# Second stage of a four-layer kernel: other order of work on VectorE and ScalarE, row statistics from half the columns

### What does this kernel compute?

```python
z = x_flat @ ternary_quant(W_syn).T + b_syn
k = max(1, int(N * (1.0 - TARGET_SPARSITY)))
topv, _ = jax.lax.top_k(z, k)
thresh = topv[:, -1:]
hidden = jnp.where(z >= thresh, jax.nn.relu(z), 0.0)
out = hidden @ ternary_quant(W_out).T + b_out
return layernorm(x + out, gamma, beta)
...
x = x + _L0_ffn_ref(_layernorm(x, axis=-1), ...)
```

### Which lines change?

`ZSTAT` is half of `ZB`: the row statistics `bn_stats` are taken of z banks 0 and 1 only, and their aggregate follows bank 1. `check` is split into `mark_bad` (the two flags) and `repair` (flag read, branch, release of h). On VectorE the tile's list becomes residual, first norm part, mask and flags, step 2, repair, scaled tokens, step 3, residual sum, z banks 0 and 1, step 4, z bank 2, last norm part, z bank 3. On ScalarE, counts 3 and 4 each come ahead of the copies of the transposed hidden tile. Not shown: the queue engine's holds now increase the same unused semaphore `passed` as VectorE's.

```diff
@@ -945,6 +945,7 @@
     x2_t = x2.rearrange("b s d -> (b s) d").rearrange("(t p) d -> t p d", p=P)
     UP = 1024.0
     ZB = N // 512
+    ZSTAT = ZB // 2
     WCH = 4
     CW = NC_ * D // WCH
     assert CW == N and WCH == DC
@@ -969,7 +970,7 @@
         hi, lo = sb("hi", [P, DC, P], F16), sb("lo", [P, DC, P], F16)
 
         z = [w_raw[:, k * N:(k + 1) * N] for k in range(2)]
-        zstats, zmv, zsd = sb("zstats", [P, ZB, 6]), sb("zmv", [P, 2]), sb("zsd", [P, 1])
+        zstats, zmv, zsd = sb("zstats", [P, ZSTAT, 6]), sb("zmv", [P, 2]), sb("zsd", [P, 1])
         step_w, nt, sgn = sb("step_w", [P, 1]), sb("nt", [P, 1]), sb("sgn", [P, N], BF16)
         nv, vsum, sgn_v = sb("nv", [P, 1]), sb("vsum", [P, 1]), sb("sgn_v", [P, N], BF16)
         esum, off = sb("esum", [P, 1]), sb("off", [P, 1])
@@ -1158,10 +1159,11 @@
                 evaluate(t, k, 2)
                 if more_ln:
                     ln_root(t + 2)
+                evaluate(t, k, 3)
                 if prev:
                     evict_hidden(t - 1, 0)
                     evict_hidden(t - 1, 1)
-                evaluate(t, k, 3)
+                evaluate(t, k, 4)
                 if more_ln:
                     high_half(t + 2)
                 if prev:
@@ -1169,7 +1171,6 @@
                     evict_hidden(t - 1, 3)
                 if prev2:
                     y_root(t - 2)
-                evaluate(t, k, 4)
                 evaluate(t, k, 5)
                 if more_z:
                     z_root(t + 1)
@@ -1239,10 +1240,12 @@
                 dve.wait_ge(z_full, t * ZB + (n + 1))
                 nc.vector.scalar_tensor_tensor(z[k][:, n * 512:(n + 1) * 512], zb[n][:], z_scale[:], syn_b[:, n * 512:(n + 1) * 512],
                                                ALU.mult, ALU.add).then_inc(z_free, 1)
+                if n >= ZSTAT:
+                    return
                 dve.wait_ge(z_free, t * ZB + (n + 1))
                 nc.vector.bn_stats(zstats[:, n, :], z[k][:, n * 512:(n + 1) * 512]).then_inc(zst_set, 1)
-                if n == ZB - 1:
-                    hold(dve, zst_set, t * ZB + ZB, passed)
+                if n == ZSTAT - 1:
+                    hold(dve, zst_set, t * ZSTAT + ZSTAT, passed)
                     nc.vector.bn_aggr(zmv[:], zstats[:]).then_inc(zmv_set, 1)
 
             def first_try(t):
@@ -1284,12 +1287,14 @@
                 if more_z:
                     next_try(t + 1, 1)
 
-            def check(t, k):
-
+            def mark_bad(t):
 
                 dve.wait_ge(v_set, t + 1)
                 nc.vector.tensor_scalar(bad[:, 0:1], vsum[:], float(2 * TOPK - 2 - N), None, ALU.is_lt).then_inc(bad_set, 1)
                 nc.vector.tensor_scalar(bad[:, 1:2], vsum[:], float(2 * TOPK - N), None, ALU.is_gt).then_inc(bad_set, 1)
+
+            def repair(t, k):
+
                 dve.wait_ge(bad_full, t + 1)
                 nc.vector.tensor_copy(flag[:], tb[0][0:1, 0:1]).then_inc(flag_set, 1)
                 hold(dve, flag_set, t * 3 + 3, passed)
@@ -1356,27 +1361,27 @@
             low_half(1)
 
             def tile(t, k, prev, prev2, more_z, more_ln):
-                if prev:
-                    hide(t - 1, 1 - k)
+                if prev2:
+                    residual(t - 2)
                 if more_ln:
                     norm_first(t + 2)
                 if prev:
-                    check(t - 1, 1 - k)
-                if more_z:
-                    evict_z(t + 1, 1 - k, 0)
+                    hide(t - 1, 1 - k)
+                    mark_bad(t - 1)
                 next_try(t, 2)
-                if prev2:
-                    residual(t - 2)
+                if prev:
+                    repair(t - 1, 1 - k)
                 if more_ln:
                     norm_rest(t + 2)
-                if more_z:
-                    evict_z(t + 1, 1 - k, 1)
                 next_try(t, 3)
                 if prev2:
                     post_first(t - 2)
                 if more_z:
+                    evict_z(t + 1, 1 - k, 0)
+                    evict_z(t + 1, 1 - k, 1)
+                next_try(t, 4)
+                if more_z:
                     evict_z(t + 1, 1 - k, 2)
-                next_try(t, 4)
                 if prev2:
                     post_rest(t - 2)
                 if more_z:
@@ -1390,10 +1395,11 @@
             next_try(0, 0)
             next_try(0, 1)
             tiles(dve, tile)
+            residual(TILES - 2)
             hide(TILES - 1, 0)
-            residual(TILES - 2)
+            mark_bad(TILES - 1)
+            repair(TILES - 1, 0)
             post_first(TILES - 2)
-            check(TILES - 1, 0)
             post_rest(TILES - 2)
             residual(TILES - 1)
             post_first(TILES - 1)
```

More of the change, by code:

```diff
@@ L992, in phase_b @@
         x_ld, r_ld, y_st = sem("x_ld"), sem("r_ld"), sem("y_st")
-        passed, passed_sp = sem("passed"), sem("passed_sp")
+        passed = sem("passed")
         ln_a, mv_set, std_set, xn_set, xT_full, hi_set, lo_set = (sem(n) for n in (
@@ L1038, in finish @@
             def finish(t, last):
-                hold(sp, yo_set, t + 2, passed_sp)
+                hold(sp, yo_set, t + 2, passed)
                 sp.dma_start(one(x2_t, t), yo[:]).then_inc(y_st, 16)
@@ L1046, in tile @@
                 if more_ln:
-                    hold(sp, xn_set, t + 2, passed_sp)
+                    hold(sp, xn_set, t + 2, passed)
                     sp.dma_start(x_in[:], one(x1_t, t + 2)).then_inc(x_ld, 16)
```

### Where does the old version spend its time?

The page is one execution under the profiler, slowest core; times in us unless marked ns, Lnnn a source line. Parts: engine busy times, 40 slices in busy tenths (PEclk is TensorE's granted clock), DMA queues, the critical chain, the costliest instruction groups (busy, mean ns, idle before and its releaser), DMA issues. The chain is left out here.

```text
span 4351.8 us, 62583 instructions
## 1 busy us (share of the span) xinstructions
PE 4085.3 (94%) x19148; PEld 2238.1 (51%) x19148; DVE 2515.8 (58%) x6162; ACT 1878.9 (43%) x4055; POOL 312.9 (7%) x225
## 2 busy tenths in 40 slices
PE   7999999999999999999994999996699999999998
PEld 3555555555555555555552444443455555555554
DVE  3644635536356264462635788885566666666665
ACT  2423424324244242432424666764354555554554
POOL 0000000000000000000001112112300000000000
PEclk9999999999999999999996999998899999999998
DMA  5103121031120311313003000001301111101110
GB/s 150 50 30 91 42 81 55 31 104 36 64 79 21 106 44 37 85 43 90 32 6 114 25 29 32 33 29 62 123 28 34 36 34 36 34 28 35 36 34 10
DMA packets 150608, 224.98 MB, mean 52 GB/s; under 512 B 8522, under 2 KB 77770, under 8 KB 149761
## 3 DMA queue, kind: packets, MB, share of 16 engines
q1 hardware_dynamic: 150401, 222.43, 16.7%
HBM read 178.96 MB, written 43.45 MB: 51 GB/s over the span
## 5 line engine op out<-in xcount | busy, mean ns | idle before, releaser
L1459 PE MATMUL b_o<-b_w_out,b_hT 128*128 128x512 f32 x800 | 350.6, 596 | 20.6 <-DVE b_y L1331 20.6
L796 PE MATMUL a_pj<-a_xT,a_wqo 128*128 128x400 f32 x1024 | 360.9, 505 | 6.5 <-issue 5.8
L832 PE MATMUL a_pj<-a_wv,a_cT 128*121 128x512 f32 x768 | 360.8, 592 | 0.0
L832 PE MATMUL a_pj<-a_wk,a_cT 128*121 128x512 f32 x768 | 354.3, 596 | 0.9 <-DVE a_cT L517 0.9
L2145 PE MATMUL c_pj<-c_wvT,c_cT 128*121 128x512 f32 x768 | 352.2, 595 | 0.0
L900 PE MATMUL a_pj<-a_qo,a_wqo 128*128 128x400 f32 x1024 | 350.0, 500 | 0.7 <-DVE a_qo L601 0.7
L2142 PE MATMUL c_pj<-c_cT,c_wkT 128*128 128x361 f32 x1024 | 344.0, 474 | 0.0
L1137 ACT ACTIVATE b_sgn<-b_w_raw,b_nt 128x2048 bf16<-128x2048 f32 x150 | 299.9, 1999 | 51.7 <-DVE b_nt L1264 34.4
L356 ACT ACTIVATE a_qo<-a_pj,a_bqw,a_qw 128x400 f32<-128x400 f32 x128 | 87.6, 685 | 501.4 <-PE a_pj L796 501.4
L1783 ACT ACTIVATE c_p<-c_p,c_low 100x361 f32<-100x361 f32 x512 | 301.6, 592 | 5.7 <-DVE c_low L2023 5.3
L342 ACT COPY a_pT<-a_tb 121x384 f32<-121x384 f32 x256 | 122.5, 479 | 412.9 <-PE a_tb L876 411.4
(11 more groups left out here) (260 smaller groups left out, 6310.7 us busy)
## 6 DMA issues: line engine op xcount, KB each, us to landing
a_wqo<-in_L_xattn_Wq_dram SPq DMA_DIRECT2D x32, 1024.0 KB, 5.1
a_wqo<-in_L_xattn_Wo_dram SPq DMA_DIRECT2D x32, 1024.0 KB, 5.3
ctxT<-a_cT SPq DMA_DIRECT2D x32, 726.0 KB, 3.9
c_cT<-ctxT SPq DMA_DIRECT2D x32, 726.0 KB, 4.8
a_c_in<-in_ctx_dram SPq DMA_DIRECT2D x32, 484.0 KB
c_f_in<-in_L_ffn_factors_dram SPq DMA_DIRECT2D x8, 1024.0 KB, 5.6
a_c_in<-in_ctx_dram SPq DMA_DIRECT2D x32, 238.0 KB
a_x_in<-in_x_dram SPq DMA_DIRECT2D x8, 800.0 KB
```

The lines of the kernel that those rows point to most:

```text
L796: last = nc.tensor.matmul(pj_bank(part, u)[:, 0:GT], wq_set(h // 4)[:, c, h % 4 * HD:(h % 4 + 1) * HD], xT[:, c, :], start=c == 0, stop=c ...
L832: last = nc.tensor.matmul(out, cT[:, jn % 2, c, e * EW:(e + 1) * EW], w[:, c, :], start=c == 0, stop=c == DC - 1)
L1459: mm = nc.tensor.matmul(ob[:], hT[:, m, :], w_out[:, m, :], start=m == 0, stop=m == NC_ - 1)
```

### How fast was the old version?

| | before |
|---|---|
| time, median of 3 runs | 4351.81 us (4347.69 to 4357.06) |
| time of the profiled execution | 4353.57 us |
| its span | 4351.8 us |
| mean granted TensorE clock | 0.979 |
| busy, TensorE / VectorE / ScalarE / GpSimd | 94% / 58% / 43% / 7% |
| HBM traffic over the span | 51 GB/s |

### What did the forecast say?

TensorE, busy 92.52 of 100 us, was taken as the bound. 22 tiles times 1.9 us of waits is 42 us, a little of it left, plus about 1 us at the stage's end: 4351.8 less 41 is 4311 us, range 4299 to 4330.

### Faster or slower?

The edit saved 1.3% of the run time.

| | before | after |
|---|---|---|
| time, median | 4352.12 us (4347.69 to 4357.06, 4 runs) | 4295.37 us (4293.94 to 4301.11, 4 runs) |
| ratio, 95% interval | | 0.9869 (0.9856 to 0.9883) |
| span of the profiled execution | 4351.8 us | 4299.3 us |
| mean granted clock | 0.979 | 0.979 |
| one steady tile (mean of 21 distances between flag counts on TensorE) | 25.44 us | 23.10 us |

The kernel is 1.3% faster, 56.8 us by the medians and 52.5 us by the two profiled executions. The time, 4295.4 us, lies under the range that was given. The "steady tile" of the last row is (2956.32 - 2421.99) / 21 before and (2905.69 - 2420.55) / 21 after: the starts of the second and of the 23rd row-count matmul pair of the stage, 21 tiles apart. By the medians the gain is larger since the profiled execution of the kernel after, 4301.11 us, was the slowest of its four.

What follows compares the result with a forecast made beforehand.

Steps and rivals of the forecast that it cites:

- The main cause: In each tile TensorE waits twice for VectorE, 1.07 us for scaled tokens and 0.83 us for the residual sum's bank.
- the size of the waits: TensorE's two idle waits per tile, 1.9 us together, would vanish in 22 tiles: 42 us, a little left as small waits.
- about 23.5 us as the shortest a tile could be: TensorE's floor per tile, from a 25.43 us tile whose idle time is nearly all the 1.9 us of waits.
- the stage's end: At the end of the stage the change was to gain about 1 us more.
- The two removed statistics: Two statistics of 0.695 us leave VectorE, 1.4 us per tile; its own round falls below TensorE's.
- ScalarE's order: ScalarE's reordered copies of the transposed hidden tile still come well before the 14.00 us output product needs them.
- VectorE's wait of 0.94 us for ScalarE ahead of step 4: This VectorE wait should vanish, as the two evictions now cover it.
- the bad-row flags some 0.6 us later: The 0.612 us residual now precedes the mask, so flags come about 0.6 us later on VectorE; nothing steady charged.
- The repair branch: Half-column statistics make one row miss its window; repair on VectorE costs some 140 us, total about 4450 us; slower 0.07.

### Why the prediction fell short

**The main cause was named rightly.** The prediction said that TensorE stands still twice per tile for VectorE and that the new order brings both results forward. The cycle that set the round runs from the flag count on TensorE over the flag read, the scaled tokens and the residual sum on VectorE to the 14 us output product and back to the next count. The change takes two z evictions with their statistics, the residual and step 2 out of the part between count and residual sum, and the scaling in it is 0.78 us shorter: from the count's start to the start of the residual sum (`b_y`) 7.31 us passed before (2803.58 to 2810.89) and 2.93 us after (2813.28 to 2816.21). Before, these 7.31 us, 0.79 us to the product's start, 13.83 us of product and 3.54 us to the next count make up the tile's 25.47 us. After, TensorE no longer waits for VectorE, its busy share rises from 92.5 to 100%, and the tile falls from 25.44 to 23.10 us. With all four statistics kept and only the order changed, the tile took 23.22 us and the kernel 4303.7 us: the order is the cause.

**The step that failed is the size of the waits: "22 tiles times 1.9 us", 42 us.** It read TensorE's loss from the idle time in the rows, 1.07 + 0.83 us per tile, and took about 23.5 us as the shortest a tile could be; it measured 23.10 us. The distances between starts say more. Of the kernel before:

```profile
2909.06 1.03 PE L1440 MATMUL b_z<-b_w_syn,b_lo 128*128 128x512 f16 x4
2911.15 0.66 PE L1429 MATMUL b_x<-b_ident,b_xn 128*128 128x128 f32 x4 [1.06 <-DVE b_xn L1230]
2911.64 1.04 PE L1450 MATMUL b_t<-b_ident,b_h 128*128 128x128 f32 x8
2913.51 14.00 PE L1459 MATMUL b_o<-b_w_out,b_hT 128*128 128x512 f32 x32 [0.83 <-DVE b_y L1331]
2927.34 1.03 PE L1440 MATMUL b_z<-b_w_syn,b_hi 128*128 128x512 f16 x4
```

From the last half of z bank 3 to the token transposes it was 2.09 us before (2909.06 to 2911.15) and 0.86 us after (2816.93 to 2817.79): 1.23 us lost where 1.06 to 1.07 was shown. From the next transposes to the output product it was 1.87 us before (2911.64 to 2913.51) and 0.87 us after (2818.23 to 2819.10): 1.00 us where 0.83 was shown. Two smaller remainders follow the two waits: the transposes 0.05 us and the product 0.09 us longer (13.83 us from its start to the next z product before, 13.74 after). That sums to 2.37 us against the 2.34 us measured over 21 tiles; so a wait cost its idle time and some 0.2 us more. Most of that is in how the rows end: one half of a z bank is shown 1.03 us long, but the next group starts 0.86 us behind it when nothing waits (eight transposes: 1.04 and 0.87 us), so 0.17 us of each wait lie under a row and count as busy. By the Trainium skill, page "Perfetto Trace Analysis", section "Tensor Engine Instruction (MATMUL, LD_WEIGHTS)", the end of a matmul in a profile is an estimate; the rows here agree, since the idle brackets come out 0.16 and 0.17 us short at the two waits. So 21 tiles gave 49.2 us and not 40.

**The second mis-sized term is the stage's end, charged with 1 us.** Between the 23rd and the last (25th) flag count 48.8 us passed before (2956.32 to 3005.09) and 42.4 us after (2905.69 to 2948.12): 6.3 us. The largest part is the last count, which had waited 5.10 us for flags that stood behind the residual sum of the tile before, and waits no longer:

```profile
3005.09 0.19 PE L1464 MATMUL b_t<-b_ones,b_bad 128*1 128x1 f32 x2 [5.10 <-DVE b_bad L1292]
```

The new order puts flags and repair ahead of that sum. Against this, about 5 us were given back behind the stage: at the last flag count the profiled kernel was 57.0 us ahead, at the third stage's first query transposes 51.8 us (3086.50 against 3034.66). There, four row scalings on VectorE took 12.8 us (4.25, 3.50, 0.43, 4.60) where they took 9.9 us (0.55, 4.33, 4.61, 0.43). In both traces each of the long ones starts while a GpSimd addition of 4.5 to 4.7 us runs and ends 0.2 to 0.3 us behind it, and the short ones start while none runs, as here in the kernel after:

```profile
3029.34 0.43 DVE L1904 TENSOR_SCALAR c_xn<-c_xn 100x512 f32<-100x512 f32 x1
3029.47 4.65 POOL L1710 TENSOR_TENSOR c_fsum<-c_fsum,c_f_in 128x2048 f32<-128x2048 f32 x1 [0.45 <-DMA c_f_in<-in_L_ffn_factors_dram]
3029.80 4.60 DVE L1906 TENSOR_SCALAR c_x_int<-c_xn 100x512 bf16<-100x512 f32 x1
```

So three scalings start inside an addition after, and two before. No kernel was run without these additions. Of the other 2.2 us given back, 1.1 us pass before VectorE starts on the third stage's weights (2948.12 to 2991.70, 43.6 us, against 3005.09 to 3047.53, 42.4 us) and 1.1 us while they are prepared. The profiled gain thus adds up: 1.4 us ahead of the second count, 49.2 and 6.3 us in the stage, less 5.1 us given back, and 0.7 us behind, in all 52.5 us, against 41 in the prediction.

**The two removed statistics, put at 1.4 us of VectorE's round.** It was right that they leave VectorE, but they bought next to nothing: put back into the new order they cost 0.12 us per tile (by the medians, 4303.7 against 4295.4 us, up to 8 us of the whole), and taken out of the old order alone they made the kernel slower, 4364.2 against 4352.7 us, since the aggregate then stood ahead of the residual sum.

**ScalarE's order.** The prediction asked only whether ScalarE's copies of the transposed hidden tile still come before the output product needs them. They did, but the point lies in the counts. With ScalarE's old list under VectorE's new one the kernel took 4368.1 us, slower than before. VectorE's step 3, which moves the threshold after count 3, now stands right ahead of the residual sum, and it needs count 3 early. VectorE's new order thus gains nothing without ScalarE's; whether ScalarE's alone gains anything was not tested.

**The collision of VectorE and GpSimd, missed as such.** Scaling the tokens on VectorE took 1.33 us beside GpSimd's addition of the output bias and takes 0.55 us now that they no longer meet. The prediction had taken the whole wait away and so had this in its sum, without saying so; with the addition left out of the kernel before, the tile fell by 0.79 us and the time from 4352.7 to 4334.7 us.

**What held.** VectorE's wait of 0.94 us for ScalarE ahead of step 4 is gone. The prediction also expected the bad-row flags some 0.6 us later in VectorE's round and charged nothing for it, and in the kernel after they cost nothing steady: the flags were finished at 2813.08 and TensorE's count started 0.20 us later, 3.54 us behind its first z product, the same 3.54 us as before (2800.04 to 2803.58). The repair branch, the way to the slower side, estimated at 140 us, was never seen: no distance between two of the 25 flag counts was longer than 24.61 us.

The range began at 4299 us, near what the waits read as idle time could give; here these were a lower bound of the loss.

### What carries over to other kernels?

Find the cycle that closes over the bounding engine and move off it whatever nobody on it waits for; work deleted elsewhere bought next to nothing here (0.12 us per tile for 1.4 us of work), and in the old order its removal moved something onto the cycle. Size a wait by the distance between the starts of the instructions around it, against the distance where there is no wait, and not by the idle time in the bracket. Before the length of an instruction is accepted as its own cost, look at what GpSimd does in the same microsecond: in the old order removing one GpSimd addition was worth 0.79 us per tile, a third of what the whole change gained.

### What did the runs show of the hardware?

A VectorE instruction of one element per partition can be as long as a GpSimd instruction. The first guess of the threshold, with two inputs in SBUF, took 0.15 us before and 1.23 us after (the medians of 25 tiles), where it starts 0.05 us behind a GpSimd addition and ends with it. The first line is of the kernel before, the other two of the kernel after:

```profile
2819.18 0.15 DVE L1252 SCALAR_TENSOR_TENSOR b_nt<-b_zsd,b_zmv 128x1 f32<-128x1 f32 x1
...
2801.51 1.27 POOL L1082 TENSOR_TENSOR b_yo<-b_xr,b_xb 128x512 f32<-128x512 f32 x1
2801.56 1.23 DVE L1255 SCALAR_TENSOR_TENSOR b_nt<-b_zsd,b_zmv 128x1 f32<-128x1 f32 x1
```

So the change left one collision and made another. With all four statistics back in the new order the same instruction comes when the addition is nearly over and takes 0.15 us. That 1.08 us less on VectorE goes some way to explain why two statistics of 0.695 us cost only 0.12 us per tile, though no run shows it alone.

In the kernel with ScalarE's old list, after TensorE had stood 1.86 us for the flags, four z matmuls took 1.57 us where they otherwise take 1.03 us and eight transposes 1.91 us where they take 1.04 us. The granted clock there was 0.65 on average, between its two levels of 1.2 and 2.4 GHz, and 1.00 again from 2715 us on:

```profile
2710.00:2712.00 2.00, 2.00 (x9) 1.04 (x7) 0.97 (x4) 0.00 (x0) 0.00 (x0) 0.65 0.00 0
2712.00:2715.00 3.00, 3.00 (x15) 2.00 (x14) 0.00 (x0) 2.00 (x3) 0.00 (x0) 0.66 0.00 0
2715.00:2725.00 10.00, 9.56 (x33) 4.98 (x32) 8.07 (x21) 7.09 (x11) 1.27 (x1) 1.00 0.00 0
```

That tile took 27.12 us, against the 25.75 to 26.15 us of most tiles of that run. Three other tiles of that run were as long (27.05 to 27.47 us), each behind a stand of 1.88 to 1.93 us. But five tiles behind stands of 1.87 to 1.89 us were not, and in those the granted clock was 1.00 over the 6 us behind the stand. So such a wait cost more than its own length in some tiles only, and its length does not tell in which.
